# A soft mixture-of-experts feed-forward scheduled by whole experts, with its short jobs in the accumulator banks of the hidden product

**Profiler page.** One profiled execution on the slowest core, in us unless ns is written; L12 is line 12 of the kernel. 1 busy time (PEld: TensorE's weight loads), 2 busy tenths in 40 slices (PEclk: granted clock), 3 DMA queues, 4 the chain that ended last, 5 costly groups with the idle time before them and its releaser, 6 DMA issues.

```text
span 2397.8 us, 53994 instructions
## 1 busy us (share of the span) xinstructions
PE 2311.5 (96%) x20538; PEld 1586.1 (66%) x20538; DVE 1257.7 (52%) x3141; ACT 1176.5 (49%) x1729; POOL 162.6 (7%) x276
## 2 busy tenths in 40 slices
PE   7999999999998969999999999999999999999998
PEld 4555555555554757777777777777777777777776
DVE  6434343343432655555555555555555555555554
ACT  3545454555654624454445445444544544454443
POOL 2000000000000440000000000000000000000000
PEclk9999999999999979999999999999999999999999
DMA  8988998889873100000000000000000000000000
GB/s 92 151 120 127 126 126 126 122 122 132 128 119 104 28 0 1 4 2 1 3 1 1 1 3 1 1 3 1 1 1 3 1 1 1 3 1 1 3 1 3
DMA packets 58744, 100.02 MB, mean 42 GB/s; under 512 B 36968, under 2 KB 44730, under 8 KB 58619
## 3 DMA queue, kind: packets, MB, share of 16 engines
q1 hardware_dynamic: 58216, 98.18, 27.9%
q10 hardware_dynamic: 405, 0.06, 0.0%
HBM read 18.55 MB, written 2.41 MB: 9 GB/s over the span
## 4 chain that ended last, share of the span: by engine, by line
PE 53%; ACT 6%; issue 2%; DVE 1%; ACTq 0%; POOL 0%; POOLq 0%; DVEq 0%
PE psf L1674 14%; PE psf L1664 12%; PE psf L1707 10%; PE psf L1688 8%; PE psf L1699 4%; PE psf L1680 3%; ACT L1751 2%; ACT L1746 2%; ACT C L1743 1%; PE psf L1704 1%; PE psf L1713 1%; ACT HF L1751 1%; PE psf L1716 1%; DVE ZT L1829 1%; ACT LT L1746 0%
## 5 line engine op out<-in xcount | busy, mean ns | idle before, releaser
L1751 ACT ACTIVATE HF<-psf 128x768 f32<-128x768 f32 x512 | 387.1, 808 | 258.9 <-PE psf L1664 258.5
L1674 PE MATMUL psf<-HF,CT 128*64 128x384 f32 x2048 | 386.9, 499 | 0.3 <-DVE YT L1799 0.3
L1664 PE MATMUL psf<-R,FD 64*128 64x384 f32 x3072 | 339.1, 352 | 7.5 <-ACT HF L1751 7.5
L1707 PEld LDWEIGHTS psf<-FW,YT 128*128 128x128 f32 (+1 forms) x1280 | 212.5, 189 | 135.1 <-issue 133.1
L621 DVE SCALAR_TENSOR_TENSOR GQ<-ps,TQB,GQ 128x512 f32<-128x512 f32 x147 | 101.5, 745 | 374.0 <-PE ps L757 374.0
L1707 PE MATMUL psf<-FW,YT 128*128 128x384 f32 (+1 forms) x1280 | 294.9, 360 | 1.8 <-DVE LT L1815 1.8
L1688 PE MATMUL psf<-FW,ZT 128*128 128x192 f32 x1536 | 291.9, 325 | 0.7 <-DVE ZT L1829 0.7
L1664 PEld LDWEIGHTS psf<-R,FD 64*128 64x128 f32 x3072 | 256.6, 185 | 52.8 <-issue 37.2
L1737 ACT ACTIVATE R<-psf 128x384 fp32r<-128x384 f32 x256 | 125.7, 491 | 297.3 <-PE psf L1707 297.3
L1826 DVE COPY ZS<-psf 128x384 f32<-128x384 f32 x256 | 142.6, 557 | 238.2 <-PE psf L1674 236.9
L1790 DVE TENSOR_TENSOR R<-psf,R 128x384 fp32r<-128x384 f32 x256 | 142.6, 557 | 237.6 <-ACT R L1737 234.9
(11 more groups left out here) (251 smaller groups left out, 2724.0 us busy)
## 6 DMA issues: line engine op xcount, KB each, us to landing
GQ<-G SPq DMA_DIRECT2D x196, 192.0 KB, 5.2
DQ<-D SPq DMA_DIRECT2D x100, 192.0 KB, 7.3
DQ<-Y SPq DMA_DIRECT2D x96, 192.0 KB, 7.6
X<-in_x SPq DMA_DIRECT2D x42, 224.0 KB, 7.9
out_tokens<-fo SPq DMA_DIRECT2D x64, 36.8 KB
FW<-in_fw SPq DMA_DIRECT2D x1, 2304.0 KB, 11.4
RAW<-in_fw SPq DMA_DIRECT2D x4, 384.0 KB, 5.0
RAW<-in_fw SPq DMA_DIRECT2D x8, 192.0 KB, 3.7
```

The source lines that it names most:

```text
L1664: ins = mm(ps[:, HB + 2 * c + img, 0:HH], D[IMG[img], e % 2, pd, P * c:P * c + P], R[IMG[img], e % 2, pr, cols], start=(n == 0), stop=(n = ...
L1674: ins = mm(ps[IMG[img], ZB, 0:HH], CT[:, i // 2 % 2, c, IMG[img]], HF[:, 2 * (i % 2) + c, img, :], start=(c == 0), stop=(c == 1))
L1707: ins = mm(b[:, 0:HH], YT[0:rows, s, py, :], W1[0:rows, pw, HH * i:HH * i + HH], start=(n == 0), stop=(n == 4))
L1751: act.activation(HF[:, 2 * (i % 2) + c, :, :], ps[:, HB + 2 * c:HB + 2 * c + 2, 0:HH], ACT.Gelu_apprx_tanh).then_inc(h_act, 1)
```

**Starting point.**

| | before |
|---|---|
| median of 3 runs | 2397.49 us |
| the profiled execution: its own time / its span | 2399.79 us / 2397.8 us |
| TensorE (PE) busy over the span | 2311.5 us, 96% |
| VectorE (DVE) busy | 1257.7 us, 52% |
| ScalarE (ACT) busy | 1176.5 us, 49% |
| GpSimd (POOL) busy | 162.6 us, 7% |
| granted TensorE clock, mean of the span | 0.981 |

**Reference program.**

```python
def _L0_ffn_ref(x, phi, w1, b1, w2, b2):
    logits = jnp.einsum('bnd,esd->bnes', x, phi)
    B, N, E, S = logits.shape
    dispatch = jax.nn.softmax(logits, axis=1)
    combine = jax.nn.softmax(logits.reshape(B, N, E * S), axis=-1).reshape(B, N, E, S)
    slots = jnp.einsum('bnd,bnes->besd', x, dispatch)
    h = jax.nn.gelu(jnp.einsum('besd,edh->besh', slots, w1) + b1[None, :, None, :])
    y = jnp.einsum('besh,ehd->besd', h, w2) + b2[None, :, None, :]
    out = jnp.einsum('besd,bnes->bnd', y, combine)
    return out
...
h = _layernorm(h + _L0_ffn_ref(h, L0_ffn_phi, L0_ffn_w1, L0_ffn_b1, L0_ffn_w2, L0_ffn_b2), axis=-1)
```

**Change tried.** The feed-forward is scheduled by whole experts, four periods to a pair in place of eight. `h` is computed for all 768 columns at once: 512 columns in four banks (0 to 3) and the other 256 columns of both slot halves in banks 4 and 5, with three GELU instructions of 1,024 columns to an expert in place of four of 768. The short jobs no longer have banks of their own: each takes a fixed bank of `h` (`bank_of`), after GELU has read that bank in this period (`given_up`), and `h` waits until all of them are evicted. `z` of both halves has a bank each (6 and 7); bank 7 is shared with `w2`, so `w2` is closed for each expert and VectorE adds it to an accumulator in SBUF (`add`), for which the second `z` waits. In TensorE's order a period is `h(e)`, `w` twice (expert e+1), `zt` twice (expert e-1), `cd(e+1)`, `w2(e-1)`, `z(e)` twice, then `h(e+1)`; `y`, `l` and `t` of the next pair lie between them in the first three periods. Three weight buffers of the preparation are given back before the feed-forward, which makes room for a larger `HF`. The numbers of products and their columns in all are the same.

```diff
 def pair_items():
-    items = [(item, at - STAGES) for item, at in (
-        (("y", 0), 0.5), (("y", 1), 1.5), (("l", 0), 2.5), (("l", 1), 3.5),
-        (("t", 0), 3.55), (("t", 1), 4.65), (("expt",), 5.25), (("expc",), 5.26), (("dt",), 6.15))]
-    for s in range(STAGES):
-        items += [(("h", s), s), (("z", s), s + 1.1), (("ze", s), s + 1.1), (("w", s), s - 1.8),
-                  (("w2", s), s + 2.3), (("zt", s), s + 1.4)]
-    items += [(("cd", e), 2 * e - (1.4 if e else 0.85)) for e in range(EXPERTS)]
-    return items + [(("sum", 0), 6.97), (("sum", 1), 7.97), (("sum", 2), STAGES + 0.95),
-                    (("out",), STAGES + 1.97), (("norm",), STAGES + 2.97)]
-
-
-ORDER = ("h", "z", "ze", "w", "w2", "out", "zt", "y", "l", "cd", "t", "expt", "expc", "dt", "sum", "norm")
+    items = [(item, at - EXPERTS) for item, at in (
+        (("y", 0), 0.31), (("y", 1), 0.36), (("l", 0), 0.6), (("l", 1), 1.36),
+        (("t", 0), 1.55), (("t", 1), 2.36), (("expt",), 2.51), (("expc",), 2.52), (("dt",), 3.05))]
+    for e in range(EXPERTS):
+        items += [(("h", e), e), (("cd", e), e - 0.5), (("w2", e), e + 1.7), (("add", e), e + 1.75)]
+        for n in range(2):
+            s = 2 * e + n
+            items += [(("z", s), e + 0.9 + 0.03 * n), (("ze", s), e + 0.9 + 0.03 * n), (("w", s), e - 0.7 + 0.05 * n),
+                      (("zt", s), e + 1.4 + 0.05 * n)]
+    return items + [(("sum", 0), 3.6), (("sum", 1), 3.97), (("sum", 2), 4.47), (("out",), 4.8), (("norm",), 5.3)]
+
+
+ORDER = ("h", "add", "z", "ze", "w", "w2", "out", "zt", "y", "l", "cd", "t", "expt", "expc", "dt", "sum", "norm")
+
+
+def bank_of(ev):
+
+    kind, i = ev
+    return {"w": i % 2, "zt": 2 + i % 2, "cd": 4, "y": 5 - i, "l": 5, "t": 5}[kind]
+
+
+READ_BY = (1, 1, 2, 2, 3, 3)
...
+        return self.job(len(self.earlier(r, ev)))
+
+    def period(self, r, ev):
+
+        at = self.events.index((r, ev))
+        return [x[1][1] for x in self.events[:at + 1] if x[1][0] == "h"][-1] if 0 in self.pairs else None
+
+    def given_up(self, r, ev):
+
+        b, at = bank_of(ev), self.events.index((r, ev))
+        if 0 in self.pairs:
+            return self.times(0, 3 * EXPERTS, 3 * self.period(r, ev) + READ_BY[b])
+        return self.times(-1, 3 * EXPERTS, 3 * EXPERTS) if -1 in self.pairs else None
     def free(self, r, ev):
-        turns = turns_of(self.pairs)
-        n = turns.index((r, ev))
-        if n >= ROTATING:
-            return self.job(self.jobs[turns[n - ROTATING]] + 1)
-        before = list(self.before)
-        if not before:
-            return None
-        earlier = [i for i, x in enumerate(before) if x[1][0] in IN_TURN][n - ROTATING]
-        return self.job(earlier + 1 - len(before))
+        at = self.events.index((r, ev))
+        for x in reversed(self.events[:at]):
+            if x[1][0] == "h":
+                break
+            if x[1][0] in JOBS and bank_of(x[1]) == bank_of(ev):
+                return self.job(self.jobs[x] + 1)
+        return None
...
         ps = ctx.enter_context(nc.psum_tensor("psf", [P, 8, 512], F32))
-        HB, ZB, OB, MB = 0, 4, 5, 6
-
-        def bank(g, r, ev):
-            return ps[:, MB + g.bank(r, ev), :] if ev[0] in IN_TURN else ps[:, ZB, HH:512]
+        ZB, OB = 6, 7
...
-        LINKS, OLINKS, O_READ, CS_READ = 5, 10, 8, 7
+        LINKS, OLINKS, CS_READ = 5, 13, 3
+        ADDED = (1, 2, 4, 11)
...
                     if kind in JOBS:
-                        b = bank(g, r, ev)
-                        if kind in IN_TURN:
-                            wait(pe, m_cp, g.free(r, ev))
+                        b = ps[:, bank_of(ev), :]
+                        wait(pe, h_act, g.given_up(r, ev))
+                        wait(pe, m_cp, g.free(r, ev))
                     if kind == "h":
-                        e, cols = i // 2, slice(HH * (i % 2), HH * (i % 2) + HH)
-                        wait(pe, m_cp, g.ready(r, ("w", i), ("cd", e)))
-                        wait(pe, h_act, g.times(r, 2 * STAGES, 2 * i))
-                        for c in range(2):
+                        wait(pe, m_cp, g.evicted(r, ev))
+                        wait(pe, h_act, g.times(r, 3 * EXPERTS, 3 * i))
+
+                        def hidden(to, c, cols):
                             for n, (pd, pr) in enumerate(((0, 0), (0, 1), (1, 0))):
                                 for img in range(2):
-                                    ins = mm(ps[:, HB + 2 * c + img, 0:HH], D[IMG[img], e % 2, pd, P * c:P * c + P],
-                                             R[IMG[img], e % 2, pr, cols], start=(n == 0), stop=(n == 2))
-                            ins.then_inc(h_mm, 1)
+                                    ins = mm(to[img], D[IMG[img], i % 2, pd, P * c:P * c + P], R[IMG[img], i % 2, pr, cols],
+                                             start=(n == 0), stop=(n == 2))
+                            return ins
+
+                        for c in range(2):
+                            hidden((ps[:, 2 * c, :], ps[:, 2 * c + 1, :]), c, slice(0, WIDE)).then_inc(h_mm, 1)
+                        for c in range(2):
+                            lo = 256 * c
+                            ins = hidden((ps[:, 4, lo:lo + 256], ps[:, 5, lo:lo + 256]), c, slice(WIDE, HID))
+                        ins.then_inc(h_mm, 1)
                     if kind == "z":
-                        wait(pe, h_act, g.times(r, 2 * STAGES, 2 * i + 2))
-                        wait(pe, z_cp, g.times(r, STAGES, i))
-                        if i < 2:
-                            wait(pe, m_cp, g.ready(r + 1, ("y", i)))
+                        e, cols = i // 2, slice(HH * (i % 2), HH * (i % 2) + HH)
+                        wait(pe, h_act, g.times(r, 3 * EXPERTS, 3 * e + 3))
+                        wait(pe, z_cp, g.times(r, STAGES, i - 1))
+                        if i % 2:
+                            wait(pe, olink, g.times(r, OLINKS, ADDED[e - 1]) if e else g.times(r - 1, OLINKS, ADDED[3]))
                         for c in range(2):
                             for img in range(2):
-                                ins = mm(ps[IMG[img], ZB, 0:HH], CT[:, i // 2 % 2, c, IMG[img]], HF[:, 2 * (i % 2) + c, img, :],
+                                ins = mm(ps[IMG[img], ZB + i % 2, 0:HH], CT[:, e % 2, c, IMG[img]], HF[:, e % 2, c, img, cols],
                                          start=(c == 0), stop=(c == 1))
                         ins.then_inc(z_mm, 1)
                     if kind == "zt":
@@ -1679,19 +1697,14 @@
                         for x in range(3):
                             ins = nc.tensor.transpose(b[:, P * x:P * x + P], ZS[:, i % 2, P * x:P * x + P], ident[:, :])
                     if kind == "w2":
-                        wait(pe, m_cp, g.ready(r, ("zt", i)))
-                        if i == 0:
-                            if g.fixed:
-                                pe.wait_ge(fw.last_in, 16 * 2)
-                            wait(pe, olink, g.times(r - 1, OLINKS, O_READ))
-                        for x in range(3):
-                            ins = mm(ps[:, OB, 0:E], ZT[:, i % 2, x, :], W2[:, 3 * i + x, :],
-                                     start=(i + x == 0), stop=(i == STAGES - 1 and x == 2))
+                        wait(pe, m_cp, g.ready(r, ("zt", 2 * i + 1)))
+                        if i == 0 and g.fixed:
+                            pe.wait_ge(fw.last_in, 16 * 2)
+                        for x in range(6):
+                            ins = mm(ps[:, OB, 0:E], ZT[:, x // 3, x % 3, :], W2[:, 6 * i + x, :], start=(x == 0), stop=(x == 5))
                         ins.then_inc(w_mm, 1)
...
                     if kind == "h":
+                        wait(act, z_mm, g.times(r, STAGES, 2 * i - 2))
                         for c in range(2):
-                            wait(act, h_mm, g.times(r, 2 * STAGES, 2 * i + c + 1))
-                            wait(act, z_mm, g.times(r, STAGES, i - 1))
-                            act.activation(HF[:, 2 * (i % 2) + c, :, :], ps[:, HB + 2 * c:HB + 2 * c + 2, 0:HH],
-                                           ACT.Gelu_apprx_tanh).then_inc(h_act, 1)
+                            wait(act, h_mm, g.times(r, 3 * EXPERTS, 3 * i + c + 1))
+                            act.activation(HF[:, i % 2, c, :, 0:WIDE], ps[:, 2 * c:2 * c + 2, :], ACT.Gelu_apprx_tanh).then_inc(h_act, 1)
+                        wait(act, h_mm, g.times(r, 3 * EXPERTS, 3 * i + 3))
+                        act.activation(HF[:, i % 2, :, :, WIDE:HID].rearrange("p c b n -> p b c n"),
+                                       ps[:, 4:6, :].rearrange("p b (c n) -> p b c n", c=2), ACT.Gelu_apprx_tanh).then_inc(h_act, 1)
...
-                    if g.fixed and ev == ("ze", EXPERTS):
+                    if g.fixed and ev == ("add", 0):
                         dve.wait_ge(fw.last_in, 16 * 2)
                     if kind == "ze":
                         wait(dve, z_mm, g.times(r, STAGES, i + 1))
```

(92 more changed lines are left out.)

**Predicted.** The prediction took TensorE to bound the feed-forward. It summed 2397 us before, plus 160 us of waits, minus 30 us of gain, to about 2527 us, and predicted 2525 us, with a range of 2450 to 2585 us.

**Outcome.** Run time went up by 6.6%.

The changed kernel takes 2554.78 us (median of 4 runs, 2550.41 to 2556.84), against 2396.37 us for the kernel before on the same chip: a ratio of 1.0658 (95% interval 1.0639 to 1.0677), 158 us slower. It was forecast slower, at 2525 us, with a range of 2450 to 2585.

A forecast was written before the change was run, and what follows sets the result against it.

The forecast's parts named there:

- TensorE sets the time of the feed-forward: Feed-forward: TensorE is busy 396.94 of 400 us, about 46 us to a pair of images, and so sets the time.
- The stalls, period by period: TensorE ahead of `w2`: 1.1 us without other jobs, about 1.8 us each in second and third periods; `y` 0.5 us.
- the four terms: Waits of `w2` in three periods and of `y` in the first: together about 5 us to a pair, times 32, 160 us.
- its chain on the other engines: ScalarE and VectorE: from the second `w` through its low part and two copies, `w2` may start about 3.4 us after it.
- TensorE's other work in that time: TensorE ahead of `w2`: 1.0 us of `w`, twice about 0.36 us of `zt`, about 0.6 us of `cd`; 2.3 us.
- The gain: TensorE in the feed-forward: small idle remainder and fewer changes between kinds of product, 1 us to a pair, 30 us in all.
- The losses: Feed-forward: added waits of `w2` and `y`, together about 5 us to a pair, 160 us in all.
- The strongest way to the other side: Ahead of `w2`: wait covered and fewer changes between products count in full, about 2365 us; chance of faster 0.13.

**Why the prediction was right, and which of its terms were too small.**

**The main cause** of the 158 us is one wait that the new order creates in three of the four experts of a pair: `w2` (the product with z transposed) needs the second transposed half of z in SBUF, and VectorE, which works strictly in order, makes that copy only after what is queued ahead of it. That is the low parts of both `w` (tokens times w1), which themselves wait for ScalarE, and in two of the periods also the eviction and reduction of the next pair's logits. TensorE idled 154.0 us ahead of `w2` in the profile after, against 0.7 us before. With nothing altered but the transposes' place (ahead of `w` and of the logits work in all engines' orders, with banks exchanged so that neither waits for GELU), that idle time was 2.4 us and the kernel took 2379.12 us in place of 2554.78: 176 us less, and 0.8% faster than the kernel before the change. The exchange also ended the wait of `y` (transposes of the next tokens) for GELU (16.4 us) and lengthened those of `cd` (transposes of the combine and dispatch matrices) and `t` (transposes of the logits) by 19.6 and 10.7 us. In the profiled executions the feed-forward became 168.8 us shorter by it, with 138.3 us less idle time of TensorE and 30.5 us less busy time; another 8.3 us lie ahead of the feed-forward, which the exchange doesn't touch.

The Trainium skill, PSUM — Partial Sum Buffer, section Engine vs sequencer instructions, calls the queues of ScalarE, VectorE and GpSimd "strict FIFO". The traces agree: in the changed kernel the transposes were finished at 1828.80 and VectorE did not touch them before 1829.17, when the `w` ahead in its order was done.

How the stalls divide between `w` and the logits work was not tried, as the exchange moved the copies ahead of both. The traces allow an estimate. In the second period TensorE was out of other work at 1804.41; with the logits maximum (1803.73 to 1805.14 on VectorE) behind them, the two copies, 1.02 us, would have been done at about 1804.7, a stall of 0.3 us in place of 1.82. In the third it was out of work at 1817.00 and the low parts of `w` ended at 1816.59, so copies made then would have left 0.6 us in place of 1.94. By this estimate the logits work makes about 2.9 of the 4.8 us to a pair, and `w` the rest.

**TensorE sets the time of the feed-forward.** This step held. It was busy 396.94 of 400 us before (a pair took 46.8 us, where the prediction read about 46) and 352.43 of 400 after, so each gap in it went into the time.

**The stalls, period by period.** The prediction took 1.1 us for a period without other jobs, about 1.8 us for each of the two that have logits work on VectorE, and 0.5 us for `y` in the first period. The trace has 1.01, 1.82, 1.94 and 0.56 us; `w2` and `y` together idled 170.4 us, and the four terms taken exactly make 5.2 us to a pair, 166 us, which the prediction rounded to 160. The stall could be read from the old trace because its chain on the other engines (second `w`, high part, low part, two copies) was predicted at 3.4 us and measured at about 3.2, from 1827.05, half way through the 1.87 us of both `w`, to 1830.24. TensorE's other work in that time was predicted at 2.3 us and measured at about 2.2, to 1829.23.

**The gain was undersized.** The prediction gave 30 us to the small remainder of idle time and to fewer changes between kinds of product. With the stalls ahead of `w2` gone, TensorE's busy time in the feed-forward is 65 us less than before, for the same products and columns. Window, length, busy time of TensorE first: before, changed, and changed with the transposes ahead of `w`:

```profile
878.70:2397.80 1519.10, 1493.80 (x9856) 1092.73 (x9856) 867.70 (x1888) 717.15 (x1087) 94.73 (x190) 0.99 0.01 2
```

```profile
886.50:2555.10 1668.60, 1459.45 (x9856) 1095.48 (x9856) 876.39 (x1984) 682.37 (x959) 93.85 (x190) 0.99 0.01 2
```

```profile
878.20:2378.00 1499.80, 1428.92 (x9856) 1077.81 (x9856) 888.51 (x1984) 691.19 (x959) 93.83 (x190) 0.99 0.01 2
```

By start to start in the timelines, `h` of an expert takes about 2.3 us after and 2 x 1.25 before, both `z` 2.73 against 2 x 1.44, both `w` 1.88 against 2 x 0.98. That is some 0.4 us to an expert, about 53 us over 128 of them. For `z` a run shows that it comes from the two being done back to back: busy for 386.9 us before and 359.5 us in the changed kernel, it went back to 386.6 us when `w2` was put between the two, and the first `z` then took 1.44 us from start to start, as before. How much of the share of `h` comes from its new widths (512 and 256 columns) and how much from grouping was not tried.

**The losses were undersized too.** They were forecast at 160 us. The feed-forward of the profiled execution became 149.5 us longer (1668.60 against 1519.10), and with the 65 us gained that makes about 214 us. The idle time in the windows above grew by 184 us of them (209.1 against 25.3): the 170.4 us of `w2` and `y`, and 21.6 us that the prediction didn't have, as `cd` waits 0.67 us in each first period for the second `y`, whose bank it shares; 7.5 us that `h` had waited for GELU before are gone. The rest is busy time. TensorE's clock fell behind some stalls (below), seven times in the changed kernel, 11 us in all. A `w2` group behind a stall takes 2.22 and not 2.12 us, about 10 us over 98 of them. Some 9 us are not assigned.

That the sum came out only 28 us low is partly luck: the losses were some 54 us larger than forecast and the gain 35 us, and the two errors offset each other. The last 7.8 us of the difference between the two profiles lie ahead of the feed-forward, which started at 886.5 us in the changed kernel and at 878.7 before. The three later kernels, which run the changed kernel's program up to there, started it at 876.6 to 878.2, so the change did not cause them. The other three executions of the changed kernel span 2548.7 to 2554.1 us against 2555.1; they have no trace, so it isn't known whether they share this delay.

**The strongest way to the other side** was that TensorE's short jobs would cover the copies and the gain would count in full, at about 2365 us. They did not in the changed order; with the transposes ahead of `w`, where the copies are covered, the kernel took 2379.12 us. A fill placed between the transposes and `w2` covers most of the wait too: with `w2` moved between the two z, the wait for the copies was 28.9 us and the kernel took 2503.91 us, though the second z then waited 58.1 us for the addition.

**What was not the cause.** z directly in front of the next `h`, the visible part of the change, is not it: with both z put behind the next `h` the kernel still took 2542.53 us. The short jobs in the banks of `h` cost something (`cd` behind `y`: 41.2 us of idle time once the transposes stood ahead), but `h`, which waits for all their evictions, idled 1.3 us in all, and with all this sharing kept and the transposes ahead of `w` the kernel ran in 2379.12 us.

**What to carry to other kernels.**

When products are grouped to save changes on the bottleneck engine, check for each product how far its operand's eviction stands behind it in the order of the engine that evicts, with everything that is queued ahead of that eviction, its waits included. The number of products between them in the bottleneck's own order doesn't tell: what counts is the time of the chain on the other engines against the work between. An eviction that is ready early and needed soon should stand ahead of one that waits for a third engine or is needed late; here this one exchange turned 6.6% slower into 0.8% faster.

**What the runs showed of the hardware that was not expected.**

A stall of 1.94 us was sometimes followed by a fall of TensorE's granted clock. In the kernel with z behind the next `h`, three adjoining stretches (6.8 us that ended with the stall, then the `w2` group, then what followed it) have, with window, length, busy time of each engine and the granted clock third from the end:

```profile
1795.00:1801.80 6.80, 4.95 (x34) 3.72 (x30) 4.32 (x10) 2.98 (x6) 0.00 (x0) 1.00 0.00 0
1801.80:1805.70 3.90, 3.81 (x12) 3.60 (x12) 0.70 (x3) 3.06 (x3) 0.00 (x0) 0.56 0.00 0
1805.70:1810.00 4.30, 4.30 (x38) 2.86 (x39) 0.72 (x2) 2.85 (x3) 0.00 (x0) 1.00 0.00 0
```

```profile
1801.89 3.90 PE L1704 MATMUL psf<-FW,ZT 128*128 128x192 f32 x12 [1.94 <-DVE ZT L1844]
...
1853.60 2.22 PE L1704 MATMUL psf<-FW,ZT 128*128 128x192 f32 x12 [1.94 <-DVE ZT L1844]
```

At a mean granted clock of 0.56, close to the lower of its two levels (1.2 of 2.4 GHz), the twelve products took 3.90 us; a pair later, after a gap of the same 1.94 us, they took 2.22 us. So the gap alone does not decide. Other groups are counted by their time, taken as a sign of the same. In that kernel 21 `w2` groups took 3.2 to 3.9 us, all of them behind stalls of 1.92 to 1.94 us, and 10 groups behind such stalls took 2.22. In the changed kernel 7 groups were slow: four behind 1.94 us (26 others behind 1.94 us were not), two behind 1.82 and one behind 2.20. The kernel with the transposes ahead of `w` and the one with `w2` between the two z had one each, behind a wait of 1.61 us. Against 2.22 us to a group these cost 30, 11, 1 and 1 us. The Trainium skill, TensorE: Matmul & The Clock Gate, section Part 1: The HAM clock gate (the "warmup" mystery), describes a gate that takes the clock to half after the engine has idled and back after it has been busy. The lower level and the return to 1.00 behind the group agree with the trace.
